# Routing in a mixture-of-experts kernel: the table of slots is summed in PSUM from one-hot products

### What is the reference?

```python
xt = layernorm(x).reshape(2048, 512)
scores = sigmoid(xt @ gate_w.T)                          # 2048 x 8
top_scores, top_idx = top_k(scores, 2)
top_scores = 2.5 * top_scores / (sum(top_scores) + 1e-20)
combine = sum(one_hot(top_idx, 8) * top_scores[..., None], axis=1)
h = einsum('td,edh->eth', xt, w1)                        # h: 352 wide
u = einsum('td,edh->eth', xt, w3)
y = einsum('eth,ehd->etd', silu(h) * u, w2)
routed = einsum('etd,te->td', y, combine)
shared = silu(xt @ sw1) * (xt @ sw3) @ sw2
return x + routed + shared
```

### What does the change do?

The table in DRAM and its 32 scatters go. Each choice's slot number is taken apart into a column (slot // 128, one of 46) and a row (slot % 128). In shared steps 1 and 2 VectorE makes, for four of the 32 columns of choices at a time, a one-hot matrix of rows (4 x 128 elements a partition), one of columns (4 x 46), and the latter times three values: the token number, and the weight's high and low part (4 x 3 x 46). TensorE multiplies the two, 128 x 138, and sums the 32 products in one PSUM bank, during shared step 2. In step 3 VectorE copies the sums into the table. The matrices lie in the second set of weight buffers, which the shared steps do not use. Steps 0 to 3 are now written out and the loop over shared groups begins at step 4. Changes to the semaphores' names and the removal of the DRAM tensor are left out below.

```diff
@@ -817,10 +817,24 @@
     ends = sb("ends", [P, E])
     starts = sb("starts", [P, E])
     place_a = sb("place_a", [P, E, NT])
-    picked = sb("picked", [P, NT, E])
+    picked = e_neg
     dest_f = sb("dest_f", [P, 2, NT])
-    dest = sb("dest", [P, 2, NT], U32)
-    entry = sb("entry", [P, NT, 2, 2], U32)
+    iota_r = sb("iota_r", [P, P])
+    iota_s = sb("iota_s", [P, 2 * NX])
+    pad_row = sb("pad_row", [P, 1])
+    slot_w = sb("slot_w", [P, 2 * NX])
+    token_f = sb("token_f", [P, 2, NT])
+    slot_g = sb("slot_g", [P, 2 * NT])
+    slot_r = sb("slot_r", [P, 2 * NT])
+    weight_f = sb("weight_f", [P, 2, NT])
+    entry = sb("entry", [P, 2 * NT, 3], F32R)
+    CH = 4
+    spare = [[half[1][part][:, :, :].rearrange("p c h -> p (c h)") for part in range(2)] for half in (w_hi, w_lo)]
+    entry_at = [spare[0][n][:, b * CH * 6 * NX:(b + 1) * CH * 6 * NX].rearrange("p (k v g) -> p k v g", v=3, g=2 * NX)
+                for n in range(2) for b in range(2)]
+    row_at = [spare[1][n][:, b * CH * P:(b + 1) * CH * P].rearrange("p (k r) -> p k r", r=P)
+              for n in range(2) for b in range(2)]
+    place_at = [y_sb[j][:, 0:CH * 2 * NX].rearrange("p (k g) -> p k g", g=2 * NX) for j in range(2)]
     iota_g = sb("iota_g", [1, NX + 1])
     past = sb("past", [1, NX + 1, E])
     group_f = sb("group_f", [1, NX + 1])
...
@@ -859,11 +873,11 @@
     def run(eng, step, between=None):
-        for G in range(2):
-            step(G, G)
+        for G in range(4):
+            step(G, G % 2)
             if between is not None and G == 0:
                 between()
-        with eng.Fori(1, (NS - 2) // 2) as k:
+        with eng.Fori(2, (NS - 2) // 2) as k:
             for b in range(2):
                 step(k * 2 + b, b)
         for G in range(NS - 2, NS + 2):
...
@@ -942,23 +956,15 @@
         nc.gpsimd.iota(iota_g[:, :], [[1, NX + 1]], base=0, channel_multiplier=0,
                        allow_small_or_imprecise_dtypes=True).then_inc(S["iota_made"], 1)
-        nc.gpsimd.iota(entry[:, :, :, 0], [[P, NT], [0, 2]], base=0, channel_multiplier=1).then_inc(S["entry_iota"], 1)
-        nc.gpsimd.iota(table[:, :, 0], [[0, 2 * NX]], base=T, channel_multiplier=1).then_inc(S["entry_iota"], 1)
-        nc.gpsimd.iota(table[:, :, 1], [[0, 2 * NX]], base=0, channel_multiplier=0).then_inc(S["entry_iota"], 1)
-        pool.wait_ge(S["entry_iota"], 3)
-        table_dram = slot_table.rearrange("(g p) w -> p g w", p=P)
-        pool.dma_start(table_dram, table[:, :, :]).then_inc(S["table_preset"], 16)
-        pool.wait_ge(S["table_preset"], 16)
-        pool.wait_ge(S["dest_made"], 1)
-        pool.wait_ge(S["entry_made"], 1)
-        for i in range(NT):
-            for j in range(2):
-                nc.gpsimd.indirect_dma_start(
-                    slot_table, bass.IndirectOffsetOnAxis(ap=dest[:, j, i:i + 1], axis=0), entry[:, i, j, :],
-                    None).then_inc(S["table_filled"], 16)
-        pool.wait_ge(S["table_filled"], 16 * 2 * NT)
-        pool.dma_start(table[:, :, :], table_dram).then_inc(S["table_landed"], 16)
-        pool.wait_ge(S["table_landed"], 16)
+        nc.gpsimd.iota(iota_r[:, :], [[1, P]], base=0, channel_multiplier=0,
+                       allow_small_or_imprecise_dtypes=True).then_inc(S["iota_made"], 1)
+        nc.gpsimd.iota(iota_s[:, :], [[1, 2 * NX]], base=0, channel_multiplier=0,
+                       allow_small_or_imprecise_dtypes=True).then_inc(S["iota_made"], 1)
+        nc.gpsimd.iota(pad_row[:, :], [[0, 1]], base=T, channel_multiplier=1,
+                       allow_small_or_imprecise_dtypes=True).then_inc(S["iota_made"], 1)
+        nc.gpsimd.iota(token_f[:, :, :], [[0, 2], [P, NT]], base=-T, channel_multiplier=1,
+                       allow_small_or_imprecise_dtypes=True).then_inc(S["iota_made"], 1)
+        pool.wait_ge(S["table_made"], 2)
         def slots_for(s, slots, made):
             if not isinstance(s, int):
...
@@ -1163,11 +1169,14 @@
             nc.vector.reciprocal(top_inv[:, :], top_sum[:, :]).then_inc(S["score_step"], 1)
             dve.wait_ge(S["score_step"], 9)
             for j in range(2):
-                nc.vector.scalar_tensor_tensor(entry[:, :, j, 1].bitcast(F32), top[:, :, j], dims["routed_scale"],
-                                               top_inv[:, :], ALU.mult, ALU.mult).then_inc(S["score_step"], 1)
-            dve.wait_ge(S["score_step"], 11)
-            dve.wait_ge(S["entry_iota"], 3)
-            dve.sem_inc(S["entry_made"], 1)
+                nc.vector.scalar_tensor_tensor(weight_f[:, j, :], top[:, :, j], dims["routed_scale"],
+                                               top_inv[:, :], ALU.mult, ALU.mult).then_inc(S["weights_made"], 1)
+            dve.wait_ge(S["weights_made"], 2)
+            flat = weight_f[:, :, :].rearrange("p j i -> p (j i)")
+            nc.vector.tensor_copy(entry[:, :, 1], flat).then_inc(S["weights_made"], 1)
+            dve.wait_ge(S["weights_made"], 3)
+            nc.vector.tensor_tensor(entry[:, :, 2], flat, entry[:, :, 1].bitcast(F32),
+                                    ALU.subtract).then_inc(S["weights_made"], 1)
         def places():
...
@@ -1210,7 +1219,45 @@
                 routed(nc.vector.tensor_tensor(picked[:, :, :], chosen[j][:, :, :],
                                                place_a[:, :, :].rearrange("p e i -> p i e"), ALU.mult))
                 routed(nc.vector.tensor_reduce(dest_f[:, j, :], picked[:, :, :], AX.X, ALU.add))
-            nc.vector.tensor_copy(dest[:, :, :], dest_f[:, :, :]).then_inc(S["dest_made"], 1)
+            spot = dest_f[:, :, :].rearrange("p j i -> p (j i)")
+            routed(nc.vector.tensor_scalar(slot_g[:, :], spot, 1.0 / P, 0.5 / P - 0.5, ALU.mult, ALU.add))
+            routed(nc.vector.tensor_scalar(slot_g[:, :], slot_g[:, :], 8388609.0, None, ALU.add))
+            routed(nc.vector.tensor_scalar(slot_g[:, :], slot_g[:, :], -8388609.0, None, ALU.add))
+            routed(nc.vector.scalar_tensor_tensor(slot_r[:, :], slot_g[:, :], -float(P), spot, ALU.mult, ALU.add))
+            dve.wait_ge(S["iota_made"], 6)
+            nc.vector.tensor_tensor(entry[:, :, 0], token_f[:, :, :].rearrange("p j i -> p (j i)"), slot_r[:, :],
+                                    ALU.subtract).then_inc(S["parts_made"], 1)
+        def place_entries(n):
+            k, b = slice(n * CH, n * CH + CH), n % 4
+            if n >= 4:
+                dve.wait_ge(S["entries_placed"], n - 3)
+            if n >= 2:
+                dve.wait_ge(S["spot_made"], n - 1)
+            nc.vector.tensor_tensor(place_at[n % 2], iota_s[:, :].unsqueeze(1).to_broadcast([P, CH, 2 * NX]),
+                                    slot_g[:, k].unsqueeze(2).to_broadcast([P, CH, 2 * NX]),
+                                    ALU.is_equal).then_inc(S["place_made"], 1)
+            nc.vector.tensor_tensor(row_at[b], iota_r[:, :].unsqueeze(1).to_broadcast([P, CH, P]),
+                                    slot_r[:, k].unsqueeze(2).to_broadcast([P, CH, P]),
+                                    ALU.is_equal).then_inc(S["row_made"], 1)
+            dve.wait_ge(S["parts_made"], 1)
+            dve.wait_ge(S["weights_made"], 4)
+            dve.wait_ge(S["place_made"], n + 1)
+            nc.vector.tensor_tensor(entry_at[b],
+                                    place_at[n % 2].unsqueeze(2).to_broadcast([P, CH, 3, 2 * NX]),
+                                    entry[:, k, :].bitcast(F32).unsqueeze(3).to_broadcast([P, CH, 3, 2 * NX]),
+                                    ALU.mult).then_inc(S["spot_made"], 1)
+        def read_table():
+            slot = ps_r[:, :, :].rearrange("p a b -> p (a b)")[:, 0:3 * 2 * NX].rearrange("p (v g) -> p v g", v=3)
+            dve.wait_ge(S["entries_placed"], 2 * NT // CH)
+            nc.vector.tensor_scalar(table[:, :, 0], slot[:, 0, :], pad_row[:, 0:1], None,
+                                    ALU.add).then_inc(S["table_made"], 1)
+            nc.vector.tensor_copy(slot_w[:, :], slot[:, 1, :]).then_inc(S["table_low"], 1)
+            dve.wait_ge(S["table_low"], 1)
+            nc.vector.tensor_tensor(table[:, :, 1].bitcast(F32), slot[:, 2, :], slot_w[:, :],
+                                    ALU.add).then_inc(S["table_made"], 1)
         def step(G, b, s=None, h=None):
...
@@ -1220,10 +1267,17 @@
                 upper_low(s + 3, 1 - b, 1)
             if routed_2:
                 turn(s + 2, h + 1, b)
+            placing = isinstance(G, int) and G in (1, 2)
+            if isinstance(G, int) and G == 3:
+                read_table()
             if s is None or not at_least(s, 0):
                 add_x1(G)
+            if placing:
+                place_entries(4 * G - 4)
             if at_most(G, LAST - 1):
                 hidden(G + 1, 0)
+            if placing:
+                place_entries(4 * G - 3)
             if s is None:
                 for j in range(2):
                     split_x(G + 2, b, j)
...
@@ -1232,8 +1286,13 @@
```

(29 more changed lines are left out.)

### Where does the old version spend its time?

How to read it: one execution, slowest core, us unless ns; L and a number is a source line. 1 busy time by engine, 2 the same in 40 slices (tenths; PEclk the granted TensorE clock), 3 DMA queues, 4 the chain that set the end, 5 groups by cost and what they waited for, 6 DMA issues and landing times. The chain is left out here.

```text
span 799.6 us, 12964 instructions
## 1 busy us (share of the span) xinstructions
PE 668.5 (84%) x3516; PEld 535.8 (67%) x3516; DVE 556.0 (70%) x914; ACT 389.6 (49%) x564; POOL 388.0 (49%) x442
## 2 busy tenths in 40 slices
PE   3799989989999799519999799888987879879891
PEld 2555555555555189319998798778876869769780
DVE  5589999999998757005478586677766758658660
ACT  3667777877877521001135454364454434535330
POOL 4477777777775302762020354344544345434422
PEclk9999999999999899759999999899998889988996
DMA  7264344344344211006167778977788867877753
GB/s 213 92 197 119 109 123 138 103 127 132 102 129 158 79 4 54 2 14 204 52 198 228 207 215 236 284 204 207 225 269 233 206 191 215 275 225 216 212 111 39
DMA packets 90012, 126.88 MB, mean 159 GB/s; under 512 B 11864, under 2 KB 51960, under 8 KB 89984
## 3 DMA queue, kind: packets, MB, share of 16 engines
q1 hardware_dynamic: 78432, 102.29, 39.9%
q0 software_dynamic: 11552, 24.25, 15.3%
HBM read 89.19 MB, written 21.05 MB: 138 GB/s over the span
## 5 line engine op out<-in xcount | busy, mean ns | idle before, releaser
L1263 PE MATMUL ps_h<-x_hi,w_hi 128*128 128x256 f32 x744 | 220.2, 296 | 52.6 <-DVE x_lo L1096 45.9
L1264 PE MATMUL ps_h<-x_lo,w_hi 128*128 128x256 f32 x744 | 218.0, 293 | 9.0 <-issue 9.0
L1265 PE MATMUL ps_h<-x_hi,w_lo 128*128 128x256 f32 x744 | 217.3, 292 | 9.4 <-issue 9.4
L1263 PEld LDWEIGHTS ps_h<-x_hi,w_hi 128*128 128x128 f32 x744 | 142.8, 192 | 57.6 <-issue 50.4
L987 POOL DMA_INDIRECT out_dram<-y_sb,slots_out x46 | 100.2, 2178 | 159.3 <-DMA out_dram<-y_sb,slots_out 106.5
L1265 PEld LDWEIGHTS ps_h<-x_hi,w_lo 128*128 128x128 f32 x744 | 143.2, 192 | 11.9 <-issue 11.9
L1264 PEld LDWEIGHTS ps_h<-x_lo,w_hi 128*128 128x128 f32 x744 | 142.8, 192 | 10.0 <-issue 8.8
L697 PE MATMUL ps_o<-probs,v_t 128*128 128x512 f32 x256 | 120.3, 594 | 0.2 <-DVE v_t L522 0.2
L1040 ACT ACTIVATE y_sb<-ps_y,slots_out 128x512 f32<-128x512 f32 x46 | 31.7, 689 | 151.2 <-DMA out_dram<-y_sb,slots_out 114.6
L1032 ACT ACTIVATE silu<-ps_h 128x256 f32<-128x256 f32 (+1 forms) x93 | 33.0, 373 | 128.8 <-PE ps_h L1265 102.7
L528 DVE TENSOR_REDUCE qmax<-ps_max 128x2 f32<-128x1024 f32 x64 | 78.3, 1224 | 15.2 <-PE ps_max L655 13.1
(11 more groups left out here) (126 smaller groups left out, 1119.1 us busy)
## 6 DMA issues: line engine op xcount, KB each, us to landing
w_f<-in_L_ffn_w_dram SPq DMA_DIRECT2D x46, 704.0 KB
w_f<-in_L_ffn_w_dram SPq DMA_DIRECT2D x23, 512.0 KB
xt<-x_rows SPq DMA_DIRECT2D x184, 64.0 KB
xd<-in_x_dram SPq DMA_DIRECT2D x64, 128.0 KB, 2.6
kd<-in_ctx_dram SPq DMA_DIRECT2D x64, 128.0 KB, 2.6
w_f<-in_L_ffn_w_dram SPq DMA_DIRECT2D x23, 192.0 KB
k_rows<-in_ctx_dram SPq DMA_DIRECT2D x64, 64.0 KB, 2.0
x<-in_x_dram SPq DMA_DIRECT2D x2, 2048.0 KB, 10.7
```

The source lines that it names most:

```text
L1263: nc.tensor.matmul(acc, hi[:, c, cols], x_hi[b][:, c, :], start=c == 0, stop=False)
L1264: nc.tensor.matmul(acc, hi[:, c, cols], x_lo[b][:, c, :], start=False, stop=False)
L1265: last = nc.tensor.matmul(acc, lo[:, c, cols], x_hi[b][:, c, :], start=False, stop=c == KC - 1)
```

### How long did it take before?

| what | value |
|---|---|
| time, median of 3 runs | 770.03 us |
| the profiled execution's span | 799.6 us (its own time apart from the span is not given) |
| busy, share of the span | PE 84%, VectorE (DVE) 70%, ScalarE (ACT) 49%, GpSimd (POOL) 49% |
| 40 slices of 20 us, PE | 3799989999989799519999799888987879879891 |
| 40 slices, DVE | 5589999999998757005478586677766758658660 |
| 40 slices, granted TensorE clock | 9999999999999899759999999899998889988996 |
| 40 slices, DMA | 7264344344344211006167778977788867877753 |

### Did it help?

Slower: a run takes 0.83% more time than it did.

| | before | after |
|---|---|---|
| time, median of 12 runs | 768.79 us (763.27 to 776.39) | 772.69 us (766.61 to 780.99) |
| ratio | | 1.0083, interval 1.0049 to 1.0117 |
| profiled execution's span | 799.6 us | 773.6 us |
| that execution's own time | not given | 775.37 us |
| shared step 0 to step 4, from its sums | 83.45 us | 62.95 us |

0.83% of 769 us is 6.4 us. The profile alone would tell the opposite: the span fell by 26 us. A run's time is its span plus 1.8 us (775.37 and 773.6), so the 799.6 us of before would be a time of about 801 us, and no timed run of before, in this set or in any later one, is above 780.6.

A forecast was written before the change was run, and what follows sets the result against it. TensorE was taken to set the pace in the shared expert, busy 10 of 10 us at full clock. From 770 us, plus 4.4 for products, plus 3 for VectorE's delay, minus 2 for an earlier table: 775.5 us, within 740 to 785.

The forecast's parts named there:

- The stall, taken mostly for no part of a timed run: Shared steps during the scatters: TensorE's near-idle stretch mostly belongs to the profiled execution; if real, the change returns about 31 us.
- An earlier table gives at most 2 us: Shared-to-routed hand-over: without the stall, last split near 368, gathers issued at 365.81 land a little later; gain at most 2 us.
- The products take 4.4 us: TensorE's stream: 32 added matmuls of 138 columns, at 72 matmuls in 10 us, take 4.4 us, somewhat more if short ones are dearer.
- VectorE's work delays TensorE by perhaps 3 us: Two shared steps: added VectorE work fills that engine and delays the gated values, costing perhaps 3 us.
- 12.6 forecast: VectorE's added work: 8 times 1,248 elements a partition, 12.6 us, over two steps of 12.65 us with 6.4 us of work each.
- the gated values: Shared steps: VectorE's values that the added work was said to delay, perhaps 3 us.
- The strong case for slower: Shared steps: TensorE waits in order for each part of four products; VectorE's 12.6 us come through whole, 787 us; slower by over 1%: 0.30.
- The sum: Whole kernel: 770 + 4.4 + 3 - 2, written as 775.5 us, the likeliest time.
- a real stall: Strongest way to faster: the stall exists without the profiler, 770 - 31 + 6 = 745 us; chance a third.
- the class that came out, within 1%: Whole kernel: time within 1% of before, chance 0.34; faster by over 1% 0.36, slower by over 1% 0.30.

### Why was the prediction right, and where it was not?

The outcome in one line: the added products and VectorE's work for them made the shared steps 12.25 us longer (62.95 us against 50.70), and the routed groups no longer waited for their table, which gave 7.7 us back (52.43 us to the first routed add against 60.09), a net of 4.6 us in the traces; the measured ratio of 1.0083 is 6.4 us (interval 3.8 to 9.0). The 12.25 us are 3.5 us of products, 5.2 us of TensorE's waits for VectorE, 2.4 us of half clock behind them, and 1.1 us more, 0.8 of it in the second 16 products, the last four of which ran at half clock.

Most of the 7.7 us is not the new table's own doing. With the products added, but the old scatters and reload kept and their table used, the way to the first routed add was 53.34 us: the longer shared steps alone pushed the last split behind the old table. Over both stretches the kernel before took 110.79 us, that one 116.58, and the changed kernel 115.38. So the two halves of the change do not add up as prices of their own: part of the added work ran in time that was waited away before, and taking the scatters out on top of it gives 1.2 us.

**The stall, taken mostly for no part of a timed run: right.** In the profile of before TensorE stood nearly idle for some 31 us. The prediction set this stall beside the 29.6 us by which the span exceeded the median time and gave a third to its being real. A second profile of the unchanged kernel had a span of 765.7 us against 799.6, with 70 matmuls in 330 to 340 us where the first had 11. I had laid it to the profiled execution; it was not in every profiled one, since the second, with the same scatters, had none. Its cause stays open.

**An earlier table gives at most 2 us: wrong.** The prediction placed the last shared split near 368 us and the landing of the gathers, issued at 365.81, a little behind it. The split was right (it ended at 367.47). But what the next step awaits is the landed rows, and these let the blocks go only at 372.81, 5.3 us after the split and 5.0 after the first gather was issued, which in this profile was at 367.80, 2.0 us later than assumed. The delay then went through VectorE, which stood 4.73 us in front of the transpose, into TensorE, which waited 2.63 and 3.35 us and ran 15 matmuls at half clock, some 1.6 us more. That is 7.6 us, against a wait of 0.6 us in the kernel with a fixed early table. An early fixed table in place of preset, scatters and reload, which leaves out the routed part of the output, shortened this stretch by 7.2 us; a table late by design, with no scatters, brought half of it back (3.7 us for blocks 2.4 us late); 32 scatters beside an early table brought back 0.95 us. The step that failed is the one from issue to readiness, and with it what TensorE pays for late blocks, in a profile whose stall had pushed the last split 32 us back and so hidden the wait. The 2 us hold only once the work is added: there, taking the scatters out gave 1.2 us.

**The products take 4.4 us: nearly right.** The first 16 ran in 1.74 us, so 32 are 3.5 us at full clock.

**VectorE's work delays TensorE by perhaps 3 us: mis-sized.** The work itself was well priced: a part of four takes 1.5 us from start to start (315.54 to 317.04), 12.0 us for eight, against 12.6 forecast. But it filled VectorE, and TensorE waited 2.05 us for a split and 3.18 us for the last two parts' matrices. The prediction had named the gated values as what comes late; TensorE waited for none of them in these steps. After these waits it ran 24 matmuls at 1.2 GHz, 2.4 us more. Together 7.6 us, not 3. Moving the second 16 products one step later, with all the work kept, took 5.75 us off the shared steps (57.20 us); its ratio was 1.0005, interval 0.9949 to 1.0061. TensorE's stand for VectorE and the half clock behind it are the largest part of the cost that the runs isolate. The strong case for slower, in which TensorE waits for each part and all of VectorE's 12.6 us come through, came about in part: two of the eight parts were waited for, and not all 12.6 us.

**The sum.** 770 + 4.4 + 3 - 2 is 775.4 (775.5 was written). Set against the kernel before, two of its terms are off by about 5 us in opposite directions, 3 for 7.6 and 2 for 7.7, so it landed near the 772.69 us by their cancelling, which is luck. Taken in the other order, with the table last, the prices are 5.8 us for the 7.4 of added work and 1.2 for 2, but the prediction had not seen the wait that covers part of the work. The range of 740 to 785 us was wide enough for a real stall, and the class that came out, within 1%, had a chance of 0.34 against 0.36 for faster. A difference of 0.8% is also hardly outside what this kernel shows against itself: the unchanged kernel had a ratio of 1.0085 to itself, interval 1.0034 to 1.0137. That the change is slower at all rests on the stages of the traces, 4.6 us, more than on its ratio, and these are of one profile each.

### What carries over to other kernels?

Before pricing what a stall in a profile would return, set the span against the timed runs: where the span lies far above them all (799.6 us against at most 780.6), take a second profile first, since the stall may be that execution's alone and may hide a real wait behind it. For work that seems hidden, compare the landing of its data, not the issue, with the moment of need. A wait that the added work itself would cover must not be counted as a gain of the other half of the change: with the work added and the old table kept, 6.75 of the 7.7 us were back. When small products are put into a full TensorE stream, place them a step behind the engine that makes their operands: here that was worth 5.75 us of the trace with the same work done, though the timed runs do not part the two kernels.

### What did the runs show of the hardware?

- 32 indirect scatters of 128 entries of 8 bytes keep GpSimd busy 7.6 of 10 us, one every 1.26 us, and leave TensorE's matmul rate untouched: 70 between 330 and 340 us with them and without them.
- Around waits of TensorE of 1.19 and 1.99 us, 0.64 us of products between them, its granted clock fell to its 1.2 GHz level, and the next 24 matmuls took 5.21 us. In the kernel before, behind a single wait of 3.35 us, 15 matmuls took 3.36 us.
- In one execution, TensorE issued matmuls of 256 columns up to 2.8 us apart for some 30 us, waiting for nothing that the profile names. It did not come back in seven other profiled executions, three of which ran the same 32 scatters on the same stretch.
